# Layer 0 of a graph network: messages and attention sums move to PSUM, two MLP banks instead of four, and a new order on ScalarE and VectorE

## The edit

`MSG` and `XI` of layer 0 become one region of PSUM (two banks), written by turns: `XI` of a chunk by ScalarE, then, after its expansion, `MSG` of the chunk ahead of it. To make room the MLP has two `WK` banks instead of four and its second product is split into two halves that straddle a step. The logits are formed in place in the PSUM bank `PROJ`, which is thus free only after the reduction over channels; the attributes are turned and projected ahead. VectorE expands the rows of chunk t+1 before it sums chunk t. ScalarE's order within a step is new: turn and attributes of t+1, the MLP weights of t-1, the factors of t, the store of t-1, the rectification of t+1. The gathers wait for the product that reads `G[b]` (`weighted`) and no longer for the scan behind it. The diff, with most of the unchanged lines left out:

```diff
                 self.G = [self.pair(f"G{g}", [P, C, w]) for g, (_, w, _) in enumerate(tables)]
-                self.MSG = sb("MSG", [P, R, 1 + C], F32, ctx)
+                if layer == 0:
+                    turns = ctx.enter_context(nc.psum_tensor(unique("TURNS"), [P, 1024], F32))
+                    rows_of = lambda n: turns[:, 0:n * (1 + C)].rearrange("p (r j) -> p r j", j=1 + C)
+                    self.MSG, self.XI = rows_of(R), [rows_of(64)] * 2
+                else:
+                    self.MSG = sb("MSG", [P, R, 1 + C], F32, ctx)
                 self.DEC = self.pair("DEC", [P, R, 1 + C])
...
                 self.decays_ready, self.scanned = self.sem("decays_ready"), self.sem("scanned")
-                self.copied_out = self.sem("copied_out")
+                self.copied_out, self.weighted = self.sem("copied_out"), self.sem("weighted")
                 if layer in (0, 2):
                     self.RAW = self.pair("RAW", [P, C, 64])
-                    self.XI = self.pair("XI", [P, 64, 1 + C])
+                    if layer == 2:
+                        self.XI = self.pair("XI", [P, 64, 1 + C])
                     self.XE = self.pair("XE", [P, 64, 1 + C])
...
                 if not first:
-                    wait(act, self.expanded, t - 1)
+                    if self.layer == 0:
+                        wait(act, self.expanded, t)
+                        wait(act, self.scanned, t - 1)
+                    else:
+                        wait(act, self.expanded, t - 1)
                 nc.scalar.activation(self.XI[b][:, :, 1:1 + C], self.RAW[b][:, :, :].rearrange("p j f -> p f j"),
...
                     before_ = self.XE[1 - b][:, :, C:C + 1]
+                wait(v, self.raw_turned, t + 1)
                 st.do(nc.vector.tensor_copy(self.XI[b][:, :, 0:1], before_))
                 st.wait()
-                wait(v, self.raw_turned, t + 1)
                 if self.layer == 2:
...
                     if not first:
-                        wait(pool, self.scanned, t - 1)
+                        if self.layer == 0:
+                            wait(pool, self.weighted, t - 1)
+                        else:
+                            wait(pool, self.scanned, t - 1)
                     pool.sem_inc(parked, 1)
...
                 H, FE, R = self.H, self.FE, self.R
-                st = Steps(v, self.b_steps, t * (3 if self.weights else 2))
+                st = Steps(v, self.b_steps, t * (2 + (self.weights and self.layer > 0)))
                 wait(v, self.decays_ready, (t + 1) * self.n_decays())
...
                     w = self.EX[b][:, 1, :, :].unsqueeze(2).to_broadcast([P, H, CH, C])
-                    st.do(nc.vector.tensor_tensor(
+                    ins = nc.vector.tensor_tensor(
                         self.MSG[:, 0:FE, 1:1 + C].rearrange("p (h c) j -> p h c j", c=CH),
-                        rows.rearrange("p j (h c) -> p h c j", c=CH), w, ALU.mult))
+                        rows.rearrange("p j (h c) -> p h c j", c=CH), w, ALU.mult)
+                    if self.layer == 0:
+                        ins.then_inc(self.weighted, 1)
+                    else:
+                        st.do(ins)
                     st.do(nc.vector.tensor_copy(self.MSG[:, FE:R, 1:1 + C], self.EX[b][:, 1, :, :]))
...
                 HID = [e.bank("HID0"), e.bank("HID1")]
-                WK = [e.bank(f"WK{i}") for i in range(4)]
+                WK = [e.bank("WK0"), e.bank("WK1")]
                 attr_t, attr_c, projected, we_in, cleared = (e.sem("attr_t"), e.sem("attr_c"), e.sem("projected"),
...
                             sp.dma_start(row_view(spread_q, t), ZQ[:, :, :]).then_inc(spread_q_zeroed, 16)
-                            if not isinstance(t, int) or t >= 2:
-                                store_weights(t - 2, n - 1, b)
-                        chunks(sp, step)
+                            if not isinstance(t, int) or t >= 3:
+                                store_weights(t - 3, n - 1 - (1 - b), 1 - b)
+                        chunks(sp, step, 4)
+                        store_weights(NCH - 3, NCH // 2 - 2, 1)
                         for b in range(2):
...
-                        def weigh(t, n, b, first):
-                            for cc in range(4):
-                                if not first:
-                                    wait(pe, wkv_out, t * 4 + (cc - 3))
-                                nc.tensor.matmul(WK[cc][:, :], ONER[:, :], B2R[:, :, :].rearrange("p a n -> p (a n)"),
-                                                 start=True, stop=False)
-                            wait(pe, rectified, t * 2 + 2)
-                            for cc in range(4):
+                        def weigh(t, b, ccs, early):
+                            for cc in ccs:
+                                if not early:
+                                    wait(pe, wkv_out, t * 4 + (cc - 1))
+                                nc.tensor.matmul(WK[cc % 2][:, :], ONER[:, :],
+                                                 B2R[:, :, :].rearrange("p a n -> p (a n)"), start=True, stop=False)
+                                wait(pe, rectified, t * 2 + 2)
                                 for a in range(2):
-                                    last = nc.tensor.matmul(WK[cc][:, a * 256:(a + 1) * 256],
+                                    last = nc.tensor.matmul(WK[cc % 2][:, a * 256:(a + 1) * 256],
                                                             HT[b][:, a, cc * P:(cc + 1) * P], W2[:, :],
...
-                        def step(t, n, b, first, last):
+                        def turn_attributes(t, n, b, first):
                             wait(pe, e.attr_in[b], (n + 1) * 16)
...
                                                 IDENT[:, :]).then_inc(attr_t, 1)
-                            if first:
-                                hide(0, 0, 0, True)
+
+                        def project_attributes(t, first):
                             wait(pe, attr_c, t + 1)
...
                               .then_inc(projected, 1)
+
+                        def step(t, n, b, first, last):
+                            if first:
+                                turn_attributes(0, 0, 0, True)
+                                project_attributes(0, True)
+                                turn_attributes(1, 0, 1, False)
+                                hide(0, 0, 0, True)
+                            else:
+                                weigh(t - 1, 1 - b, (2, 3), False)
                             if not last:
+                                project_attributes(t + 1, False)
+                                if not isinstance(t, int) or t < NCH - 2:
+                                    turn_attributes(t + 2, n + 1, b, False)
                                 hide(t + 1, n + b, 1 - b, False)
-                            weigh(t, n, b, first)
+                            weigh(t, b, (0, 1), first)
                         chunks(pe, step)
+                        weigh(NCH - 1, 1, (2, 3), False)
...
-                        def ahead(t, n, b, first):
-                            e.turn(act, t, n, b, first)
+                        def take_attributes(t, first):
                             wait(act, attr_t, t + 1)
...
                                 nc.scalar.activation(WKV[b][:, 2 * cc:2 * cc + 2, :].rearrange("p c n -> p (c n)"),
-                                                     WK[cc][:, :], ACT.Copy).then_inc(wkv_out, 1)
+                                                     WK[cc % 2][:, :], ACT.Copy).then_inc(wkv_out, 1)
...
                         def step(t, n, b, first, last):
-                            early = isinstance(t, int) and t < 2
                             if first:
-                                ahead(t, n, b, True)
+                                e.turn(act, 0, 0, 0, True)
+                                take_attributes(0, True)
                                 rectify(0, 0, True)
+                            if not last:
+                                e.turn(act, t + 1, n + b, 1 - b, False)
+                                take_attributes(t + 1, False)
+                            if not first:
+                                take_weights(t - 1, before(n, b), 1 - b, isinstance(t, int) and t < 3)
                             e.factors(act, t, n, b, first)
+                            if not first:
+                                e.store_rows(act, t - 1, before(n, b), 1 - b, isinstance(t, int) and t < 3)
                             if not last:
-                                ahead(t + 1, n + b, 1 - b, False)
                                 rectify(t + 1, 1 - b, isinstance(t, int) and t < 1)
-                            e.store_rows(act, t, n, b, early)
-                            take_weights(t, n, b, early)
-                        chunks(act, step)
+                        chunks(act, step, 4)
+                        take_weights(NCH - 1, NCH // 2 - 1, 1, False)
```

(31 more changed lines are left out.)

## What the kernel has to compute

```python
xl = x @ W_l + b_l;  xr = x @ W_r + b_r                     # [n, 64]
e  = edge_attr_16 @ W_e                                     # [E, 64]
g  = leaky_relu(xl[src] + xr[dst] + e, 0.2)                 # heads of 16
logits = einsum('ehc,hc->eh', g, att)
ex    = exp(logits - segment_max(logits, dst)[dst])
alpha = ex / (segment_sum(ex, dst)[dst] + 1e-16)
out   = segment_sum(xl[src] * alpha, dst) + bias            # then norm, gelu, residual
...
wk = relu(edge_attr_64 @ k_w1 + k_b1) @ k_w2 + k_b2         # of layer 1, [E, 128]
wv = relu(edge_attr_64 @ v_w1 + v_b1) @ v_w2 + v_b2         # of layer 1, [E, 128]
```

## Baseline

| | us |
|---|---|
| median of three timed runs | 6362.41 (6358.99 to 6367.2) |
| the profiled execution | 6369.66, its span 6367.9 |
| busy in the span: TensorE / VectorE / ScalarE / GpSimd | 2929.2 / 3862.5 / 1654.2 / 4035.3 |
| busy from 300 to 1200 us, inside layer 0's edge phase: TensorE / VectorE / ScalarE / GpSimd | 617.50 / 618.89 / 493.13 / 602.90 of 900 |

### Its profile

The page is one execution under the profiler, slowest core; times in us unless marked ns, Lnnn a source line. Parts: engine busy times, 40 slices in busy tenths (PEclk is TensorE's granted clock), DMA queues, the critical chain, the costliest instruction groups (busy, mean ns, idle before and its releaser), DMA issues. The chain is left out here.

```text
span 6367.9 us, 57308 instructions
## 1 busy us (share of the span) xinstructions
PE 2929.2 (46%) x12289; PEld 2280.2 (36%) x12289; DVE 3862.5 (61%) x5823; ACT 1654.2 (26%) x2639; POOL 4035.3 (63%) x3690
## 2 busy tenths in 40 slices
PE   0566666762699999999999510000000530000000
PEld 0333433441588888888887410000000520000000
DVE  2566666765598989998988645555554532222223
ACT  0455555552011211211111112222222221111110
POOL 3666666763676766766666447777776037677674
PEclk8778877876799999999999755555555675555555
DMA  7566666662899999999999413333332361111111
GB/s 262 173 204 206 211 206 206 215 204 90 204 261 252 267 256 255 261 258 259 244 251 249 128 54 93 95 93 95 95 95 79 126 243 50 45 52 48 47 51 38
DMA packets 390073, 1038.22 MB, mean 163 GB/s; under 512 B 150396, under 2 KB 173632, under 8 KB 348948
## 3 DMA queue, kind: packets, MB, share of 16 engines
q1 hardware_dynamic: 221348, 727.15, 39.5%
q0 software_dynamic: 112240, 167.72, 10.8%
q10 hardware_dynamic: 56448, 142.93, 6.1%
HBM read 645.61 MB, written 391.67 MB: 163 GB/s over the span
## 5 line engine op out<-in xcount | busy, mean ns | idle before, releaser
L1250 PE MATMUL COLS<-CF,XF 128*128 128x256 f32 x7840 | 1730.8, 382 | 5.7 <-DVE XF L1295 5.7
L1250 PEld LDWEIGHTS COLS<-CF,XF 128*128 128x128 f32 x7840 | 1498.7, 192 | 210.2 <-DVE XF L1295 6.1
L699 POOL DMA_INDIRECT G<-xl_tab,IDX_src x784 | 859.8, 1097 | 433.6 <-issue 245.6
L1218 POOL DMA_INDIRECT G<-x_tab,HERE x784 | 886.5, 1131 | 293.7 <-issue 214.2
L1459 PE MATMUL CP<-IDENT,LROW 128*68 128x128 f32 (+1 forms) x15 | 4.3, 422 | 2311.4 <-DVE SM L1535 1204.1
L699 POOL DMA_INDIRECT G<-kv_tab,IDX_src x784 | 853.0, 1088 | 264.8 <-issue 261.0
L699 POOL DMA_INDIRECT G<-rel_tab,IDX_rel x784 | 763.0, 973 | 321.4 <-issue 242.2
L814 ACT ACTIVATE OUT<-SC 128x544 f32<-128x544 f32 (+2 forms) x392 | 553.1, 1411 | 1317.9 <-DVE SC L1354 773.2
L1459 PEld LDWEIGHTS CP<-IDENT,LROW 128*68 128x68 f32 (+1 forms) x15 | 1.9, 158 | 2313.4 <-DVE SM L1535 1205.5
L755 DVE TENSOR_TENSOR MSG<-G,EW 128x512 f32<-128x512 f32 x98 | 99.8, 1019 | 846.5 <-ACT DEC L803 437.3
L1293 DVE TENSOR_TENSOR XF<-XT,SHB 128x4096 f32<-128x4096 f32 x98 | 433.6, 4424 | 108.4 <-issue 54.2
(11 more groups left out here) (228 smaller groups left out, 4767.0 us busy)
## 6 DMA issues: line engine op xcount, KB each, us to landing
SHB<-ea9t SPq DMA_DIRECT2D x98, 1280.0 KB
wkv_tab<-WKV SPq DMA_DIRECT2D x98, 1024.0 KB
SHB<-ea9t SPq DMA_DIRECT2D x98, 1024.0 KB
WKV<-wkv_tab SPq DMA_DIRECT2D x98, 1024.0 KB
scan<-OUT ACTq DMA_DIRECT2D x196, 288.0 KB
scan<-OUT ACTq DMA_DIRECT2D x98, 576.0 KB
rel_tab<-YS SPq DMA_DIRECT2D x25, 2048.0 KB, 7.1
RAW<-spread SPq DMA_DIRECT2D x196, 256.0 KB
```

What stands on the lines that cost most here:

```text
L699: pool.indirect_dma_start(out=self.G[g][b][:, c, :], out_offset=None, in_=tab, in_offset=bass.IndirectOffsetOnAxis(ap=self.IDX[which][b][: ...
L1218: pool.indirect_dma_start(out=e.G[0][b][:, col, :], out_offset=None, in_=x1_tab, in_offset=bass.IndirectOffsetOnAxis(ap=HERE[b][:, col:col ...
L1250: last = nc.tensor.matmul(acc, XF[b][:, k, edges_], CF[:, k, :], start=(k == 0), stop=(k == 4))
```

## Forecast, written ahead of the run

Without VectorE's large waits, GpSimd's 11.3 us a chunk was to bound layer 0: the step from 13.14 to about 11.4 us, 98 x 1.74 = 170 us less, 6192 us, range 6100 to 6285.

## On the chip

The kernel now needs 3.8% more time.

| | before | after |
|---|---|---|
| median of 8 runs, us | 6366.43 (6354.24 to 6383.6) | 6610.80 (6580.47 to 6623.77) |
| ratio to before | | 1.0381, 95% interval 1.0361 to 1.0401 |
| span of the profiled execution, us | 6367.9 | 6609.2 |
| layer 0's gathers, first to last start, us | 178.0 to 1461.0 | 176.5 to 1687.6 |

The change was forecast to save 170 us and cost 244. The loss lies where the change acts: layer 0's gathers take 1511.1 us from the first to the last instead of 1283.0, which is 228.1 of the 241.3 us between the two spans. The windows of the kernel after show it: first the stretch of the earlier trace rows, then one late stretch and the step behind it. The columns are the length, the busy time (and count) of TensorE, its weight loads, VectorE, ScalarE and GpSimd, the granted TensorE clock as a share of full speed, the DMA share and GB/s.

The account below looks back on a forecast made before the run.

Parts of the forecast that it names:

- wait for the decays: Layer 0, VectorE waiting for ScalarE: 1.2 us a chunk (78.8 in all), to be filled by the expansion ahead.
- VectorE's two large waits: Layer 0: 1.7 us a chunk for the projection and 1.2 us for ScalarE's decays, both to be taken away.
- 9.0 us of work: VectorE's work in a layer 0 chunk of 13.14 us; its idle time there was 4.1 us.
- GpSimd's 11.3 us a chunk: GpSimd's layer 0 work with issue gaps, (603.2 + 172.6) / 68.5, expected to remain; step from 13.14 to about 11.4 us.
- the 1.7 us wait for the projection: Layer 0, VectorE's idle time a chunk, 118.8 us in all; claimed to go once the projection is made a step ahead.
- The counter-case: Two banks: MLP's second half and ScalarE's copies wait for each other, factors 2.5 us late, 13.9 us step; slower's chance 0.07.
- VectorE's own times: Layer 0: expected to change little, as the transposed reads of 1.04 and 1.08 us stay.
- operands in PSUM: Layer 0: might let the gathers run faster than 1.1 us, so that the step falls further than forecast.

## Looking back

### Why the prediction was wrong

The forecast was 6192 us, 2.7% faster; the kernel took 6610.8 us, 3.8% slower.

- **The main cause of the loss.** While GpSimd's gathers run on, TensorE's results reach ScalarE late, about once in two chunks and by up to some 10 us; why they do is open. Both kernels have this: from 300 to 1200 us ScalarE's waits of that kind sum to 194.3 us before and 233.0 us after. In the kernel before they fell behind the exponentials and decays of a chunk, where ScalarE had time to spare. The change put the emptying of the MLP banks ahead of the decays, and cut the banks that hold the MLP weights from four to two, so that a late result also stops TensorE's next fill. VectorE's wait for the decays rose from 1.1 to 4.0 us a chunk, GpSimd waited 276.7 us for VectorE's product, and the step grew from 13.14 to 15.72 us.
- **What shows it.** With the decays put back ahead of the emptying, and nothing else, the changed kernel took 1.0138 of the kernel before; with four banks (and the operands back in SBUF) and nothing else 1.0099; with both 1.0026; as changed 1.0381. And with half the gathers left out, which ends the late results, the kernel before took 6147.8 us and the changed one 6081.0 (0.9746 and 0.9616 of the kernel before on the same chip; the granted TensorE clock was also higher then, 0.92 and 0.91 against 0.80 and 0.76). With TensorE punctual, the change with the same order and the same two banks is a gain of 1.3% (0.9616 / 0.9746), the 6081.0 being a single run.
- **The step that failed.** "The change takes VectorE's two large waits away ... With 9.0 us of work and little waiting VectorE no longer sets the step", so that GpSimd's 11.3 us a chunk remain. The forecast read the 1.7 us wait for the projection as a matter of order that an earlier issue cures. It was a mean over 34 chunks without any wait and 34 with waits of up to 8.5 us, and the long ones came from TensorE's results being late for ScalarE's copy of the turned attributes, which the projection is made from. Issued earlier, the lateness goes elsewhere: to the decays as changed (4.0 us a chunk), to the projection with the decays first (3.7), to the projection and the gathered rows with both parts undone (2.9). GpSimd's work did fall, to (438.3 + 185.5) / 57.25 = 10.9 us a chunk, but it set nothing: its waiting rose to 4.8 us a chunk.
- **The sign that was there.** In the trace of before ScalarE's copy of the turned attributes waited 194.3 us for a signal with no recorded sender, in 33 waits of up to 11.0 us, while TensorE's transpose was recorded as long done. The forecast had looked at what VectorE waits for, and not at what the engine before it in the chain waits for.
- **The counter-case had the right place and the wrong size.** The forecast's strongest way to the other side named the emptying of two banks ahead of the factors, but priced it by punctual 0.6 us copies: 2.5 us later, a step of 13.9 us, 6436 us, at a chance of 0.07. The copies did take 0.6 us; it was the late results ahead of them that made the step 15.72 us.
- **What was right.** Where VectorE had waited 118.8 us in 900 for the projection it now waits 45.1, of which 37.5 are for gathered rows. VectorE's own times hardly changed: 1085 ns for the message product, 1043 before. The expansion does fill about half of the wait for the decays when TensorE is punctual: 0.55 us a chunk are left with half the gathers, against 1.14 us (93.6 / 82) in the kernel before cut likewise. And operands in PSUM did speed up the gathers, 957 ns against 1101, with 1049 when messages and expansion operands went back to SBUF. It isn't that VectorE worked less beside them: with the decays first on ScalarE, VectorE was busy for 608.0 of 900 us and a gather took 964 ns, and with those operands back in SBUF as well for 637.2 us, and a gather took 1091. The Trainium skill, "SBUF — State Buffer", section "Who interferes with whom", says that a VectorE instruction with two SBUF inputs contends with a GpSimd instruction that reads SBUF, and one with at most one SBUF input, outside the 2-port modes, doesn't. The direction agrees, 957 against 1101 ns; no run here singles out one VectorE instruction.

### What to carry to other kernels

When an engine's wait is ended by a signal to which no recorded instruction answers, suspect a lateness that an earlier issue only moves: here it came back ahead of the decays, or ahead of the projection again. Look at the longest wait, and not at the mean, before you call a wait a matter of order. In the loop that sets the pace, don't put the draining of a side product ahead of what the slow engine waits for; here two calls changed places on one engine and it was worth 2.4%. And buffers between two engines are what absorbs lateness: ask what the same order costs if one engine answers 10 us late, before two of four banks are given to something else.

### What was not expected of the hardware

- **TensorE's results can be seen far later than the profile ends them; here with 8 gathers a chunk, and not with 4.** With 8 gathers a chunk ScalarE's longest waits of this kind were 11.0 us before and 10.0 us after; with 4 a chunk there was none in either kernel. Moving one store per chunk from SyncE's queue to ScalarE's, and with it the wait for ScalarE's copies, took the sum from 233.0 to 134.8 us in 900, in one run.
- **SyncE is slow in the same stretches.** Behind the store issued at 703.98 us its next issues came at 711.18 and 717.57; in the undisturbed step the same three came at 724.07, 724.69 and 725.30. It isn't only waiting: from 300 to 1200 us in the kernel after, 183 of its 934 register and branch instructions, which carry no wait, took more than 0.5 us, mostly 0.70, where the median of all is 0.04. In the kernel before it was 163 of 1092; with half the gathers 12 of 1316 after (to 1150 us) and 47 of 1318 before.
- **The clock adds to it.** From 703.7 to 707.3 us the granted clock was 1.00 (2.4 GHz), and four matmuls of the second product took 1.03 us. TensorE then had no recorded matmul for 11.8 us, and from 719.1 to 724.1 the granted clock averaged 0.66, so in part at the lower level of 1.2 GHz, and the same four took 1.91 us. That makes the refilling of two banks dearer at just the wrong time, but it isn't the lateness: the results were late that had been computed at 1.00.
- **What stays open.** Whether TensorE itself finishes late or only its signals arrive late, and why it goes with the gathers and with SyncE's store, isn't settled by these runs. One lead was not followed: no run changes the loop, whose body is two chunks, and a late stretch comes about once in a pass. In the kernel after, the first slow instruction of SyncE comes 1.4 us behind TensorE's branch at the loop's end (median of 29 passes). But in the kernel before the late chunks are the odd ones up to chunk 53 and mostly the even ones from chunk 56 on, so a fixed place in the loop doesn't explain it alone. What is settled is where the lateness falls and what that costs.
